# Mix products between the shift products, and constant products at attention's start

**Profile.** One profiled execution on the slowest core, in us unless ns is written; L12 is line 12 of the kernel. 1 busy time (PEld: TensorE's weight loads), 2 busy tenths in 40 slices (PEclk: granted clock), 3 DMA queues, 4 the chain that ended last, 5 costly groups with the idle time before them and its releaser, 6 DMA issues.

```text
span 1876.8 us, 21682 instructions
## 1 busy us (share of the span) xinstructions
PE 1617.0 (86%) x8385; PEld 1348.4 (72%) x8385; DVE 836.8 (45%) x1262; ACT 453.3 (24%) x788; POOL 316.0 (17%) x321
## 2 busy tenths in 40 slices
PE   0886995655999999994579998999999989999994
PEld 0886884644877878773458887788888868888883
DVE  6785554442676767764432333433211143232322
ACT  3773111331232323321420011212110031120110
POOL 3000000006455555421610000100000010000000
PEclk9996997885888989886779999999999989999997
DMA  0345333234233333313532221522322152142331
GB/s 10 87 112 197 128 133 134 95 72 149 72 120 107 116 109 105 120 32 146 199 120 85 85 93 62 180 104 87 147 96 86 59 179 104 62 160 95 112 113 45
DMA packets 100475, 202.58 MB, mean 108 GB/s; under 512 B 24774, under 2 KB 58846, under 8 KB 100378
## 3 DMA queue, kind: packets, MB, share of 16 engines
q1 hardware_dynamic: 77274, 126.43, 20.3%
q0 software_dynamic: 23104, 74.83, 12.0%
HBM read 147.29 MB, written 53.92 MB: 107 GB/s over the span
## 4 chain that ended last, share of the span: by engine, by line
PE 43%; DVE 3%; DMA 3%; ACT 2%; DVEq 2%; issue 1%; POOL 0%; SPq 0%; POOLq 0%; ACTq 0%
PE layers_y_ps L1660 27%; PE layers_sum_ps L1624 14%; PE layers_turn_ps L1643 2%; ACT layers_w_hi L1707 1%; DMA layers_raw<-in_L_gnn_W_self 1%; DMA layers_raw<-in_L_gnn_W_neigh 1%; DVE layers_w_lo L1774 1%; DVE layers_y L710 1%; DVEq L1812 1%; ACT layers_plain L1740 0%; DVEq L1818 0%; DVE layers_ln_stats L704 0%; DMA layers_counts<-counts_d 0%; DVEq L705 0%; DVE layers_turned_lo L1782 0%
## 5 line engine op out<-in xcount | busy, mean ns | idle before, releaser
L1138 POOL DMA_INDIRECT attention_got<-xl_d,attention_src x200 | 212.5, 1063 | 556.0 <-DMA attention_src<-in_src_held 387.6
L1660 PE MATMUL layers_y_ps<-layers_w_hi,layers_turned_hi 128*128 128x512 f32 x840 | 271.5, 405 | 10.0 <-DVE layers_turned_lo L1782 10.0
L1817 DVE TENSOR_TENSOR layers_y<-layers_y_ps,layers_side 128x1024 f32<-128x1024 f32 x50 | 61.2, 1224 | 484.5 <-PE layers_y_ps L1660 482.5
L1660 PE MATMUL layers_y_ps<-layers_w_lo,layers_turned_hi 128*128 128x512 f32 x840 | 266.0, 399 | 0.0
L1660 PE MATMUL layers_y_ps<-layers_w_hi,layers_turned_lo 128*128 128x512 f32 x840 | 265.4, 398 | 0.0
L1624 PE MATMUL layers_sum_ps<-layers_parts_hi,layers_counts 128*128 128x512 f32 x600 | 190.5, 399 | 7.5 <-POOL layers_parts_lo L1571 5.6
L1660 PEld LDWEIGHTS layers_y_ps<-layers_w_hi,layers_turned_hi 128*128 128x128 f32 x840 | 161.2, 196 | 43.1 <-DVE layers_turned_lo L1782 11.5
L1660 PEld LDWEIGHTS layers_y_ps<-layers_w_lo,layers_turned_hi 128*128 128x128 f32 x840 | 162.9, 194 | 35.3
L1624 PE MATMUL layers_sum_ps<-layers_parts_lo,layers_counts 128*128 128x512 f32 x600 | 187.4, 394 | 0.0
L1660 PEld LDWEIGHTS layers_y_ps<-layers_w_hi,layers_turned_lo 128*128 128x128 f32 x840 | 162.3, 193 | 34.8
L1624 PEld LDWEIGHTS layers_sum_ps<-layers_parts_hi,layers_counts 128*128 128x128 f32 x600 | 112.6, 191 | 30.4 <-issue 6.3
(11 more groups left out here) (253 smaller groups left out, 2260.5 us busy)
## 6 DMA issues: line engine op xcount, KB each, us to landing
layers_counts<-counts_d SPq DMA_DIRECT2D x30, 640.0 KB, 3.9
attention_dst_wide<-in_dst_held SPq DMA_DIRECT2D x20, 640.0 KB
layers_rest<-x_d SPq DMA_DIRECT2D x23, 512.0 KB, 3.6
self_d<-layers_y POOLq DMA_DIRECT2D x20, 512.0 KB, 2.9
layers_side<-self_d SPq DMA_DIRECT2D x20, 512.0 KB, 3.9
layers_x<-x_d SPq DMA_DIRECT2D x17, 512.0 KB, 4.7
layers_raw<-in_L_gnn_W_self POOLq DMA_DIRECT2D x16, 512.0 KB, 4.9
layers_raw<-in_L_gnn_W_neigh POOLq DMA_DIRECT2D x16, 512.0 KB, 4.7
```

The source lines that it names most:

```text
L1138: pool.indirect_dma_start(got[s][:, t, :], None, xl_d, bass.IndirectOffsetOnAxis(src[s][:, t:t + 1], 0))\
L1660: last = nc.tensor.matmul(y_ps[n % 2][:, a:a + HALF], rows_in[:, k, :], w[:, begin + k, a:a + HALF], start=(k == 0 and p == 0), stop=(k == ...
L1817: nc.vector.tensor_tensor(out, product, side[:, :], ALU.add).then_inc(y_ps_free, 1)
```

**Old kernel.**

| what | value |
|---|---|
| time, median of three | 1876.88 us |
| the profiled execution, its own time | 1878.55 us |
| its span | 1876.8 us |
| matrix engine busy | 1617.0 us (86%) |
| vector, scalar, gather engine busy | 836.8, 453.3, 316.0 us |
| mean granted clock of the matrix engine | 0.907 |

**Computes.**

```python
msg = xl[src] + xr[dst]
act = jnp.where(msg > 0, msg, NEG_SLOPE * msg)
e = jnp.einsum('ehd,hd->eh', act, att)
m = jax.ops.segment_max(e, dst, num_segments=n)
p = jnp.exp(e - m[dst])
denom = jax.ops.segment_sum(p, dst, num_segments=n)
alpha = p / (denom[dst] + 1e-16)
out = jax.ops.segment_sum(alpha[..., None] * xl[src], dst, num_segments=n)
```

**Modification.** Four tiles of a mix (tiles 6 to 9 of the visit before) are issued by `take_shift` after the second, fourth, sixth and eighth shift product; tile 5 stays where the second half was, tiles 0 to 4 where the first half was. The last mix keeps its whole second half. `finish` and the store come one visit later. `fill` issues products of constants into the second mix accumulator that nobody reads: 32 ahead of the first pair, where the wait for `cleared` has moved behind them, four after each pair step of visit 0 and of the first three of visit 1, and two after every second shift product of visit 0, where no mix stands yet.

```diff
+    SHIFT_MIX = range(PAIRS_HELD + 1, SUB_TILES)
+    FIRST_FILL = 32
...
-            for j in range(3, SUBS):
+            load(3)
+            for j in range(4, SUBS):
                 load(j)
-                store(j - 3)
-            for j in range(SUBS - 3, SUBS):
+                store(j - 4)
+            for j in range(SUBS - 4, SUBS):
                 store(j)
...
-            pe.wait_ge(cleared, 3)
-
             def messages(i):
                 j, q, b = i // PAIRS_HELD, i % PAIRS_HELD, i % 2
                 s = j % 3
+                if i == 0:
+                    pe.wait_ge(cleared, 3)
...
             def take_shift(j):
                 pe.wait_ge(shift_ready, j + 1)
+                late = iter(SHIFT_MIX)
                 for t in range(SUB_TILES):
                     nc.tensor.matmul(score_ps[j % 2][:, t, :], hot_t[j % 3][:, t * P:(t + 1) * P],
                                      shift[j % 2][:, :, :].rearrange("p k t -> p (k t)"), start=False, stop=False,
                                      skip_group_check=True)
+                    if t % 2 and j >= 1:
+                        mix(j - 1, [next(late)] if t < 2 * len(SHIFT_MIX) else [])
+                    elif t % 2:
+                        fill(2)
...
-            def mix(j, half):
-                tiles = range(half * PAIRS_HELD, (half + 1) * PAIRS_HELD)
-                pe.wait_ge(weighed, 2 * j + half + 1)
-                if half == 0 and j >= 2:
-                    pe.wait_ge(out_ready, j - 1)
+            def mix(j, tiles):
                 for t in tiles:
+                    if t % PAIRS_HELD == 0:
+                        pe.wait_ge(weighed, 2 * j + t // PAIRS_HELD + 1)
+                    if t == 0 and j >= 2:
+                        pe.wait_ge(out_ready, j - 1)
...
-                if half:
-                    last.then_inc(mixed_in, 1)
-
+                    if t == SUB_TILES - 1:
+                        last.then_inc(mixed_in, 1)
+
+            def fill(n):
+                for _ in range(n):
+                    nc.tensor.matmul(mix_ps[1][:, :, :].rearrange("p h d -> p (h d)")[:, 0:PAIR],
+                                     g["mask"][:, 0:SUB], g["att_wide"][:, :, :].rearrange("p k e -> p (k e)"),
+                                     start=True, stop=True)
+
+            fill(FIRST_FILL)
...
                 if q == 4 and 1 <= j <= SUBS:
-                    mix(j - 1, 0)
-                if q == 0 and j >= 2:
-                    mix(j - 2, 1)
+                    mix(j - 1, range(PAIRS_HELD))
+                if q == 0 and 2 <= j <= SUBS:
+                    mix(j - 2, [PAIRS_HELD])
+                if q == 0 and j == SUBS + 1:
+                    mix(j - 2, range(PAIRS_HELD, SUB_TILES))
+                if j == 0 or (j == 1 and q < 3):
+                    fill(4)
...
-                if q == 1 and j >= 2:
+                if q == 1 and 3 <= j <= SUBS:
+                    finish(j - 3)
+                if q == 0 and j == SUBS + 1:
+                    finish(j - 3)
+                if q == 1 and j == SUBS + 1:
                     finish(j - 2)
```

**Outcome.** Slower: a run takes 1.3% more time than it did.

The change made the kernel slower: 1916.16 us median of ten runs against 1876.97 us before, a ratio of 1.0134 with a 95% interval from 1.0087 to 1.0182. The ratio leaves disturbed executions out, so it is smaller than that of the two medians. The profiled execution took 1905.88 us.

The account below looks back on a forecast made before the run. The matrix engine was taken to bound attention, busy 38.5 of 40 us. A held clock less 0.6 us of new wait gains 1.7 us in each of 18 visits, 31 us, the start zero: 1846 us, range 1830 to 1868.

Parts of the forecast that it names:

- nothing is added: Attention, matrix engine: from visit 2 on the moved mix tiles add nothing to the engine's work.
- the 1.9 us of the prediction: Attention visits: four mix tiles between the shift products make the shift's end come 1.9 us later.
- The clock was expected to hold in most visits: Attention: the clock's fall after the shift goes in most visits; a held clock saves at most 2.3 us a visit.
- The reading behind the step: One attention visit: clock at 1.00 through the ten four-column shift products, falling to 0.50 some two microseconds after them.
- the slow stretch of the visit that it looked at: One attention visit of about 19.4 us: 4.6 us at half clock, lasting until the second half of the mix.
- The new wait: Attention: the first weighting meets a faster matrix engine after the later shift's end; 0.6 us of new wait a visit.
- The constant products at the start: First visits: fills before any gather and 42 others, about 7 us at full clock; effect on the start put at zero.
- The other way that was named: Attention: clock falls all the same, later shift's end adds 1 us a visit, fills 7 us: 1902 us; slower 0.09.

**Why the prediction was wrong.**

**The main cause.** The four mix tiles stand singly between the shift products. With everything of the change kept and only these four tiles put into one run, the kernel took 0.9885 of the time before instead of 1.0134. The alternation harms in two ways, of about the same size: with the mix moved and no constant products, the time at half clock of an execution (twice its span times what its mean granted clock lacks to 1) went from 370 to 417 us, which is 23 us of time, and the span less half of that time from 1706 to 1725 us.

**The engine has more to do; the prediction said that nothing is added.** This step failed. From visit 2 on the same products are issued, but they take longer. A visit at full clock had 16.74 us of work before and 17.68 us after. With the tiles in one run (two changes between mix and shift products) it was 16.98 us, in two runs (four changes) 17.21 us, alternating (eight) 17.68 us: 0.24, 0.47 and 0.94 us more, so 0.12 us for each change, and 17 us in 18 visits. The prediction priced a tile by the mix in a run, 0.48 us; alone it takes 0.58 us from its start to that of what follows, the tile 5 that stayed behind too, so five tiles take 2.9 us in place of 2.3 us. The ten shift products take 1.46 us between the tiles in place of 1.10 us in a run. That is the 0.94 us. The shift therefore ends 2.7 us later, not the 1.9 us of the prediction. The weight loads of the changed kernel show what is different at a change:

```profile
576.71 0.30 PEld L1198 LDWEIGHTS attention_score_ps<-attention_shift,attention_hot_t 128*128 128x128 f32 x2 [0.39 <-issue]
577.02 0.19 PEld L1217 LDWEIGHTS attention_mix_ps<-attention_weighted,attention_hot 128*63 128x63 f32 x2
```

and so do those of the kernel with the four tiles in one run, eight records:

```profile
587.09 1.50 PEld L1216 LDWEIGHTS attention_mix_ps<-attention_weighted,attention_hot 128*63 128x63 f32 x8
588.99 0.52 PEld L1197 LDWEIGHTS attention_score_ps<-attention_shift,attention_hot_t 128*128 128x128 f32 x4 [0.39 <-issue]
```

In a run of mix tiles the loads follow each other, and from the second on each begins 0.22 us ahead of its product. At each change the load begins together with its product (both at 576.71 us, and both at 577.02 us at the change back); from mix to shift that is 0.39 us after the last load has ended, and it happens four times in the alternation and once in one run. The Trainium skill, TensorE: Matmul & The Clock Gate, "Architectural detail: the array is 16× 32×32, not 1× 128×128", says that the engine can pull weight loads ahead of products in flight. The trace agrees within a run and does not show it at this change.

**The clock was expected to hold in most visits, and did not.** This step failed too. In the profiled executions the fall came in 14 of 18 visits after and in 13 before. The time at half clock of an execution stayed where it was (353 us against 348 us), though the constant products had taken some 30 us of it off attention's start; with the mix moved alone it rose by 47 us. The reading behind the step was right in this: the falls do hang on what the engine does around the shift, since with the four tiles in one run there the time at half clock went from 370 us before to 270 us, where the constant products alone brought it to 340 us. What was wrong is that the same tiles would do it in any order. Before a fall the engine of the changed kernel did single mix tiles and pairs of shift products, the fall products, and a score. With the tiles in one run after the sixth shift product the clock held through these in 16 of 18 visits. With the run after the second product, and with two runs of two, it held there in about half of the visits, in profiled executions that had more time at half clock (311 and 332 us) than the medians of their runs (299 and 272 us). Why single tiles don't hold it is not shown: the same work is then spread over a longer time, but whether that is what counts, or where in time the stretch falls, wasn't separated. The Trainium skill, TensorE: Matmul & The Clock Gate, "Why this matters for your kernels", lays the loss of clock in mid-kernel to idle gaps between bursts of products. Six of the nine falls in the kernel with one run do follow a gap, of 1.1 to 1.5 us, which is shorter than the page speaks of, and two gaps of that length brought no fall. Most falls of the changed kernel, with the engine busy 1.00 in the microseconds around them, follow no gap. The prediction also read the slow stretch of the visit that it looked at as lasting until the second half of the mix. It ended at 723.3 us, with the first half, two microseconds before the second began.

**The new wait.** The prediction put 0.6 us a visit on the matrix engine's waiting for the first weighting, because the shift ends later. Where the clock holds that is about right in size: with the four tiles in one run it waited 14.5 us in 340 us, some 0.8 us a visit, against 7.1 us or 0.4 us a visit before, so 0.4 us are new. In the changed kernel no such wait of any length is left in these 340 us, in visits at full clock either; why isn't shown. So the loss isn't a wait.

**The constant products at the start** were put at zero, and were: alone they made 1.0004 of the time before.

**The other way that was named** had nearly the time that was measured, 1902 us, with the clock falling all the same, but with 1 us of waiting a visit and 7 us of constant products as its price. The microsecond was there, as 0.94 us of work of the matrix engine; the 7 us were not, and the longer time at half clock, which it did not name, took their place. So the near number is in part luck. It was given a chance of 0.09: the sum took the time of a product as its own and not as that of the product in its surroundings.

**What to carry to other kernels.**

Products that fill a thin stretch are first tried in a run, not one by one: the same four tiles made this kernel 1.15% faster in one run and 1.34% slower when alternated with four-column products. Price a product at its new place from rows where it has such neighbours, not from a run of its kind. Read the time at half clock over several runs, as one execution can mislead: with two runs of two tiles it was 332 us in the profiled one and 272 us in the median. And a clock that is won uncovers the next wait: here it was for the weighting, and six of the nine falls that were left came right behind it.

**What the runs showed of the hardware.**

Not every change of operands costs. In visit 0 of the changed kernel the same shift products alternate with the constant ones (L1225, two records), and there is no loss:

```profile
478.21 0.28 PE L1198 MATMUL attention_score_ps<-attention_shift,attention_hot_t 128*128 128x4 f32 x2
478.35 0.43 PE L1225 MATMUL attention_mix_ps<-edges_att_wide,edges_mask 128*63 128x256 f32 x2
478.62 0.28 PE L1198 MATMUL attention_score_ps<-attention_shift,attention_hot_t 128*128 128x4 f32 x2
```

Two shift products take 0.14 us there from their start to that of the next product, and 0.31 us between mix tiles. The constant products have as few weight columns as the mix (63) and nearly as many moving ones (256 against 260). What differs is that the mix reads plain fp32 tiles and takes two records a tile, where the shift, the constant products, and wide products of 512 columns that one run put between the shift products, also at no loss (0.14 us again), read fp32r tiles. That this is the reason fits all three, and wasn't tried by itself.
